# One barrier at stage ends, next norm's statistics per token tile, projection quarters behind the last products, ternary rounding on VectorE and ScalarE

**Profile.** The page is one execution under the profiler, slowest core; times in us unless marked ns, Lnnn a source line. Parts: engine busy times, 40 slices in busy tenths (PEclk is TensorE's granted clock), DMA queues, the critical chain, the costliest instruction groups (busy, mean ns, idle before and its releaser), DMA issues. The chain is left out here.

```text
span 1208.1 us, 18308 instructions
## 1 busy us (share of the span) xinstructions
PE 1119.0 (93%) x7376; PEld 843.7 (70%) x7382; DVE 552.8 (46%) x1120; ACT 457.1 (38%) x870; POOL 261.1 (22%) x241
## 2 busy tenths in 40 slices
PE   7999999999999999899999998997799986698958
PEld 5557777777777777678777886673477764578846
DVE  5003222222225453426474225767345556657678
ACT  4324333344543333321103222850345567145221
POOL 0001111000000000504335641962020000463253
PEclk9999999999999999999999999999899998799979
DMA  8023423142423332606422316340726442220031
GB/s 318 19 90 123 152 85 142 54 160 88 160 88 125 114 107 88 200 10 202 133 79 79 96 35 253 140 148 35 305 103 231 171 178 80 79 62 1 1 95 46
DMA packets 57844, 141.11 MB, mean 117 GB/s; under 512 B 5280, under 2 KB 14624, under 8 KB 53152
## 3 DMA queue, kind: packets, MB, share of 16 engines
q1 hardware_dynamic: 46816, 110.58, 26.8%
q10 hardware_dynamic: 10944, 29.36, 6.5%
HBM read 101.12 MB, written 38.80 MB: 116 GB/s over the span
## 5 line engine op out<-in xcount | busy, mean ns | idle before, releaser
L150 PE MATMUL bank<-ahead_ctx_hi,ahead_w_hi 128*128 128x512 f32 x384 | 160.5, 418 | 10.4 <-DVE ahead_w_lo L707 8.4
L150 PE MATMUL bank<-ahead_ctx_hi,ahead_w_lo 128*128 128x512 f32 x384 | 151.4, 394 | 0.0
L150 PE MATMUL bank<-ahead_ctx_lo,ahead_w_hi 128*128 128x512 f32 x384 | 151.1, 394 | 0.0
L736 DVE CUSTOM_DVE_ANT_0 xa_prob<-bank,xa_bias 128x512 f32<-128x512 f32 x64 | 41.7, 690 | 175.3 <-PE bank L548 165.4
L150 PEld LDWEIGHTS bank<-ahead_ctx_hi,ahead_w_hi 128*128 128x128 f32 x384 | 72.9, 190 | 55.9 <-issue 42.2
L150 PE MATMUL bank<-xa_wv_hi,ahead_ctx_hi 128*128 128x512 f32 x256 | 104.4, 408 | 0.0
L361 ACT ACTIVATE xa_v<-bank 128x512 f32<-128x512 f32 x64 | 38.3, 599 | 174.6 <-PE bank L150 174.6
L150 PE MATMUL bank<-xa_wv_lo,ahead_ctx_hi 128*128 128x512 f32 x256 | 101.2, 395 | 0.0
L150 PE MATMUL bank<-xa_wv_hi,ahead_ctx_lo 128*128 128x512 f32 x256 | 101.0, 394 | 0.0
L237 ACT ACTIVATE ahead_staging<-bank 128x512 f32<-128x512 f32 x64 | 38.0, 594 | 165.0 <-PE bank L150 161.2
L150 PEld LDWEIGHTS bank<-ahead_ctx_hi,ahead_w_lo 128*128 128x128 f32 x384 | 72.7, 189 | 16.1
(11 more groups left out here) (298 smaller groups left out, 2366.8 us busy)
## 6 DMA issues: line engine op xcount, KB each, us to landing
ahead_staging<-in_ff_w SPq DMA_DIRECT2D x32, 512.0 KB, 4.6
ahead_kv_d<-ahead_staging ACTq DMA_DIRECT2D x64, 256.0 KB, 2.0
xa_kv<-ahead_kv_d SPq DMA_DIRECT2D x8, 2048.0 KB, 8.0
xa_ctx_raw<-in_ctxT SPq DMA_DIRECT2D x32, 256.0 KB, 3.4
ahead_ctx_d<-ahead_ctx_hi SPq DMA_DIRECT2D x6, 1024.0 KB, 5.7
ahead_ctx_d<-ahead_ctx_lo SPq DMA_DIRECT2D x6, 1024.0 KB, 7.5
ahead_ctx_hi<-ahead_ctx_d ACTq DMA_DIRECT2D x6, 1024.0 KB, 6.0
ahead_ctx_lo<-ahead_ctx_d ACTq DMA_DIRECT2D x6, 1024.0 KB, 8.8
```

The costliest lines, as they stand in the source:

```text
L150: last = pe.matmul(out, lhsT[i], rhs[j], start=start and n == 0, stop=stop and n == 2)
L736: dve.tensor_tensor_reduce(prob[:, slot, :], core.bank[BS[r]][:, :], bias[:, :], -scale, 3.0e38, ALU.add, ALU.min, neg_max[:, slot:slot + ...
```

**Old kernel.**

| | before |
|---|---|
| median of 3 runs | 1210.91 us |
| profiled execution's own time | 1209.89 us |
| its span | 1208.1 us |
| PE busy | 1119.0 us (93%) |
| PE weight load busy | 843.7 us (70%) |
| DVE busy | 552.8 us (46%) |
| ACT busy | 457.1 us (38%) |
| POOL busy | 261.1 us (22%) |
| granted TensorE clock, mean | 0.976 |

**Reference program.**

```python
x = x + xattn0(ln(x), ctx)           # 16 heads of 64, 512 context keys per sequence
h = ln(x)
x = x + mixer(h)                     # ln, conv, ln, q/k/v with running sums, ln, gelu FFN 512-2048-512
x = x + bitlinear_ffn(ln(x))         # act_quant: clip(round(v * 127 / max|v|), -128, 127) / scale
x = x + xattn1(ln(x), ctx)           # 16 heads of 32
x = x + retention(ln(x))
x = channel_mix(ln(x))               # added to x
# _layernorm(x): (x - mean) / sqrt(var + 1e-5), per token over 512 features
```

**Change tried.** Semaphores of a stage that has just ended are not given to the next stage, and `close_stage` has no barrier of its own behind the clearing. At the end of the first attention, the mixer and the ternary stage, VectorE updates x tile by tile and computes the statistics of the next norm right behind each tile; the next stage begins with `normalise_tokens` alone. Filling work is moved from the start of the next stage behind the last product. In the first attention the last four groups hold four quarters each, one of them between transposes and values, two more stand before the last values, and the split of the outputs is done group by group; the transposes of z stand before the last of the first four value products, and the first chunk of the key weights is loaded in two halves. In the ternary stage ScalarE does the subtraction that ends the rounding, and GpSimd scales no pairs. The ends of the second attention and of retention change only by the barrier.

```diff
 def semaphores(core, tag, names):
-    got = [core.nc.alloc_semaphore(name=f"{tag}_{n}") for n in names.split()]
+    free = [n for n in core.nc.free_semaphores if n not in core.just_freed]
+    got = [core.nc.alloc_semaphore(name=f"{tag}_{n}", num=i) for n, i in zip(names.split(), free, strict=False)]
...
 def close_stage(core):
+    core.just_freed = {s.num for s in core.stage_semaphores}
     core.nc.clear_and_free_semaphores(core.stage_semaphores)
-    core.nc.all_engine_barrier()
     core.stage_semaphores = []
+class NextNorm:
...
+    def inverse(self, dve, t):
+        dve.wait_ge(self.std, t + 1)
+        dve.reciprocal(self.core.ln_rs[:, t:t + 1], self.core.ln_sd[:, t:t + 1]).then_inc(self.inv, 1)
+
+    def vector(self, dve, update, x_done):
+        core = self.core
+        for t in range(NT):
+            update(t)
+            dve.wait_ge(x_done, t + 1)
+            dve.bn_stats(core.ln_raw[:, t, :], core.x[:, t, :]).then_inc(self.part, 1)
+            dve.wait_ge(self.part, t + 1)
+            dve.bn_aggr(core.ln_mv[:, t, :], core.ln_raw[:, t, :]).then_inc(self.stats, 1)
+            if t:
+                self.inverse(dve, t - 1)
+        self.inverse(dve, NT - 1)
+
+    def scalar(self, act, t):
+        act.wait_ge(self.stats, t + 1)
+        act.activation(core.ln_sd[:, t:t + 1], core.ln_mv[:, t, 1:2], ACT.Sqrt, bias=core.const("eps")).then_inc(self.std, 1)
+
+def normalise_tokens(core, dve, dst, done):
+    for t in range(NT):
+        dve.tensor_scalar(dst[:, t, :], core.x[:, t, :], core.ln_mv[:, t, 0:1], core.ln_rs[:, t:t + 1],
+                          ALU.subtract, ALU.mult).then_inc(done, 1)
 # first attention
...
-            ahead_units = {self.LAST + 1: 1, self.LAST + 2: 1, self.LAST + 3: 1}
+            ahead_quarters = {G: (3, 1) for G in range(self.LAST, self.LAST + groups)}
...
-                    self.load_w(sp, self.w_k, wk_raw, wk_in, c)
+                    if c == 0:
+                        self.load_half(sp, self.w_k, wk_raw, wk_in[0], 1)
+                    else:
+                        self.load_w(sp, self.w_k, wk_raw, wk_in, c)
...
-                for u in range(nv // 2):
+                for u in range(nv // 2 - 1):
                     project_v0(u)
                 pe.wait_ge(x_in, 32)
                 pe.wait_ge(self.k_done, nk)
                 transpose_tokens(pe, core, ZT, z, z_done, zT_ps, zT_done)
+                project_v0(nv // 2 - 1)
...
-                        ahead.tensor(pe, AHEAD, 4 * ahead_units.get(G, 0))
+                        before, between = ahead_quarters.get(G, (0, 0))
+                        ahead.tensor(pe, AHEAD, before)
                         if G:
                             transposes(G - 1)
+                        ahead.tensor(pe, AHEAD, between)
...
                 transposes(ALL - 1)
+                ahead.tensor(pe, AHEAD, 2)
                 values(ALL - 1)
-                for ch in range(n_ch):
-                    pe.wait_ge(wo_lo_done, ch + 1)
-                    pe.wait_ge(o_lo_done, ch + 1)
-                    for t in range(NT):
-                        n = slice(t * P, (t + 1) * P)
+                for chs, t in tail_order(n_ch):
+                    n = slice(t * P, (t + 1) * P)
+                    for ch in chs:
...
+                ahead.tensor(pe, AHEAD, 2)
...
+                        if G > self.LAST + 1:
+                            split_out_hi(G - 2)      # and split_out_lo(G - 2) on VectorE
...
+                next_norm.vector(dve, update, y_done)
 # mixer
-            ahead.tensor(pe, AHEAD, 16)
+            ahead.tensor(pe, AHEAD, 12)
...
+                        if m == HC and t < NT - 1:
+                            last.then_inc(tile_ps, 1)
...
+            ahead.tensor(pe, AHEAD, END)             # END = 7
...
-            for t in range(NT):
-                dve.wait_ge(y_ps, HC)
+            def update(t):
+                dve.wait_ge(*((tile_ps, t + 1) if t < NT - 1 else (y_ps, HC)))
...
+            next_norm.vector(dve, update, y_done)
 # ternary stage
-        EARLY, PER_M, BETWEEN, LATE = 4, 3, (3, 1, 2), 3
+        EARLY, PER_M, BETWEEN, LATE, END = 16 - MIXER_END, 3, (3, 1, 2), 2, 1
+        WHOLE = HC - 4
...
-            ahead.tensor(pe, AHEAD, 4 * EARLY)
+            ahead.tensor(pe, AHEAD, EARLY)
...
-            for m in range(HC):
+            for m in range(WHOLE):
                 pe.wait_ge(hq_done, m // 2 + 1)
                 for t in range(NT):
-                    last = pe.matmul(core.bank[t][:, :], hq[:, m // 2 % 2, m % 2, t * P:(t + 1) * P], w2[:, m, :],
-                                     start=(m == 0), stop=(m == HC - 1))
+                    last = out_part(t, m)
                 last.then_inc(y_ps, 1)
                 if m < 4 * LATE:
                     ahead.tensor(pe, AHEAD, 1)
+            pe.wait_ge(hq_done, HC // 2)
+            for t in range(NT):
+                for m in range(WHOLE, HC):
+                    last = out_part(t, m)
+                last.then_inc(tile_ps, 1)
+            ahead.tensor(pe, AHEAD, 4 * END)
...
+            for j in range(HC // 2):                 # ScalarE
...
+                act.wait_ge(clip_done, j + 1)
+                if j >= 2:
+                    act.wait_ge(y_ps, 2 * (j - 1))
+                act.activation(hq[:, j % 2, :, :], h[:, 2 * j:2 * j + 2, :], ACT.Copy, bias=-ROUND).then_inc(hr_done, 1)
...
-            for j in range(1, HC // 2, 2):           # GpSimd
-                scale_pair(pool, j).then_inc(hs_odd, 1)
...
-            for j in range(HC // 2):
-                if j % 2:
-                    dve.wait_ge(hs_odd, j // 2 + 1)
-                else:
+            for j in range(HC // 2 + 1):
+                if j < HC // 2:
                     scale_pair(dve, j).then_inc(hs_done, 1)
-                    dve.wait_ge(hs_done, j // 2 + 1)
-                h2 = h[:, 2 * j:2 * j + 2, :]
-                dve.tensor_scalar(h2, h2, 127.0, -128.0, ALU.min, ALU.max).then_inc(clip_done, 1)
-                dve.wait_ge(clip_done, j + 1)
-                if j >= 2:
-                    dve.wait_ge(y_ps, 2 * (j - 1))
-                dve.tensor_scalar(hq[:, j % 2, :, :], h2, ROUND, -ROUND, ALU.add, ALU.add).then_inc(hq_done, 1)
+                    dve.wait_ge(hs_done, j + 1)
+                    h2 = h[:, 2 * j:2 * j + 2, :]
+                    dve.tensor_scalar(h2, h2, 127.0, ROUND, ALU.min, ALU.add).then_inc(clip_done, 1)
+                if j >= 1:
+                    dve.wait_ge(hr_done, j)
+                    q2 = hq[:, (j - 1) % 2, :, :]
+                    dve.tensor_scalar(q2, q2, -128.0, None, ALU.max).then_inc(hq_done, 1)
 # second attention
-                ahead.tensor(pe, AHEAD, 4 * ahead_early)     # 4 quarters
+                ahead.tensor(pe, AHEAD, EARLY[0])            # 6
                 transpose_tokens(pe, core, ZT, z, z_done, zT_ps, zT_done)
+                ahead.tensor(pe, AHEAD, EARLY[1])            # 2
```

More of the change, by code:

```diff
@@ L615, in split_w_hi @@
                     act.activation(hi[:, c, :], raw[:, c, :], ACT.Copy).then_inc(self.hi_done, 1)
-                for c in range(NC):
+                self.load_half(act, self.w_k, wk_raw, half_in, 0)
+                self.split_ctx_hi(act, 0, 0)
+                act.wait_ge(half_in, 16)
+                act.activation(self.wk_hi[:, 0, 0:512], wk_raw[:, 0, 0:512], ACT.Copy).then_inc(half_hi_done, 1)
+                act.wait_ge(wk_in[0], 16)
+                act.activation(self.wk_hi[:, 0, 512:], wk_raw[:, 0, 512:], ACT.Copy).then_inc(self.hi_done, 1)
+                for c in range(1, NC):
                     self.split_ctx_hi(act, 0, c)
@@ L627, in _ @@
                 act.wait_ge(self.lo_done, 2 * NC)
-                for u in range(nv // 2):
+                for u in range(nv // 2 - 1):
                     self.copy_v(act, V0[u % 2], 0, u)
-                for c in (0, 1):
-                    self.split_ctx_hi(act, 1, c)
                 for t in range(NT):
@@ L636, in _ @@
                                    ACT.Copy).then_inc(zT_done, 1)
+                self.copy_v(act, V0[(nv // 2 - 1) % 2], 0, nv // 2 - 1)
+                for c in (0, 1):
+                    self.split_ctx_hi(act, 1, c)
                 for ch in range(n_ch):
@@ L657, in copy_probT, with split_out_hi @@
                         act.activation(probT[:, r, :], core.bank[BT[n % 2]][:, :], ACT.Copy).then_inc(pT_done, 1)
+                def split_out_hi(G):
+                    act.wait_ge(s_done, per_ch * (G + 1))
+                    act.wait_ge(o_done, G + 1)
+                    for ch in range(2 * (G % groups), 2 * (G % groups) + 2):
+                        act.activation(o_hi[:, ch, :], q_all[:, ch, :], ACT.Copy).then_inc(o_hi_done, 1)
                 def copy_projection(b, kind, i):
@@ L684, in _ @@
                 copy_probT(ALL - 1)
[L685 to L688, removed]
+                for G in (ALL - 2, ALL - 1):
+                    split_out_hi(G)
+                for t in range(NT):
```

(20 more changed lines are left out.)

114 lines of the change are left out of this document (76 added, 38 removed).

**Predicted.** TensorE bounds the kernel, busy 1119.0 of 1208.1 us, so only 89 us of idle time and lower-clock time can be won. The terms sum to about 13 us saved: 1198 us, range 1190 to 1206.

**Effect.** Faster: a run takes 1.7% less time than it did.

| | before | changed |
|---|---|---|
| median | 1211.63 us (4 runs) | 1189.58 us (4 runs, 1188.37 to 1191.02) |
| ratio, 95% interval | | 0.9828 (0.981 to 0.9846) |
| profiled execution: time, span | 1209.89, 1208.1 us | 1191.02, 1189.2 us |
| PE busy | 1119.0 us | 1117.5 us |
| PE idle (span less busy) | 89.1 us | 71.7 us |

The kernel got 22 us faster; 13 us were forecast. The median lies 0.4 us under the low end of the range; by the ratio, 0.9828 of the 1210.91 us that stood before the forecast, it is 1190.1 us, at that end. The profiled execution is the slowest of the four and shows 18.9 us of it: 17.4 us less idle TensorE and 1.5 us less busy time for the same products. In a second profile of the changed kernel the busy time is 1111.0 us and the idle time 72.6 us.

A forecast was written before the change was run, and what follows sets the result against it.

The forecast's parts named there:

- Stage ends: Ends of first attention, mixer and ternary stage: gaps of about 3, 1.5, 3 us, saving 2 us; two later ends 1 us.
- Waits of the values: First attention: 5.5 us of waits for transposed probabilities; quarters in between should take 3.5 us of them.
- Transposes of z and the output split: Moved transposes in both attentions give 2.5 us; the output split at the first attention's end, slow clock included, gives 2.5.
- First load: Kernel start: loading the first weights in halves gives 1 us of the 8.4 us wait.
- Rounding: Ternary stage: 2 of the 4.6 us wait for rounded features go; last two pairs wait together for one ScalarE round.
- Clock: Time at the lower clock can be won; a slow clock counted within the output split's 2.5 us, no separate size.
- Given back: Second attention: with less filling work it returns about 1 us of the gain.
- strongest way to the other side: Longer VectorE tails leave three gaps near 5 us, PE restarts slowly, rounding starves the last product: 1214 us; slower 0.04.

**Why the prediction was right in direction and too small.**

The main cause of the measured 22 us is that TensorE, the busiest engine (93% of the span before), waits less: its idle time fell from 89.1 to 71.7 us with the same products. The forecast said that only idle time and time at the lower clock could be won, and that held. Its sum of 13 us, down to 1198 us, was too small; 1189.6 us were measured, at the low end of its range. Some words first: a quarter is a piece of filling work for TensorE, 0.7 us of a later stage's products that can stand anywhere; the filled stage ends are those of the first attention, the mixer and the ternary stage. By term:

- **Stage ends.** The forecast gave the three filled stage ends 2 us and two later ones 1 us. Measured: 9.8 to 4.4 us at the three, and about 1 us at the others. The step that was sized wrongly is the handover between two stages. VectorE's tail of updates and statistics was expected to take 7.5 us and took 6.8 to 7.1; products and quarters were expected to cover 5.5, 7 and 5.3 us of it and covered 5.4, 6.8 and 5.3. The gaps foreseen, 3, 1.5 and 3 us, leave some 0.9 us on top for the handover, with half the barrier taken as saved; it took 0.3 to 0.5, and the gaps came to 1.7, 0.4 and 2.3 us. Of the 1.20 us from VectorE's last instruction to its next, 0.53 us were left with the second barrier alone taken away, and 0.32 with the whole change. That barrier alone gave 0.994 of the time before (0.9916 to 0.9963), and some 3 us less waiting at stage ends.
- **What closed the gaps was not what the change puts forward.** A kernel with neither the early statistics nor the quarters behind the last products, but with one barrier and x updated tile by tile behind products that finish tile by tile, had gaps of 1.3 us at all three ends and ran at 0.981 of the time before, the same as the full change (0.983 and 0.981 in two sessions). The early statistics alone, without quarters to hide them, were 10 to 12 us slower than that (0.991). The quarters alone, with the norm back at the start, showed no gain either (0.985). The two parts pay for each other. The forecast saw the longer tail but not that the pair was worth nothing that these runs can tell, with intervals of 2 to 4 us to either side.
- **Waits of the values.** In the first attention the product with the values waits for a copy of the transposed probabilities. 3.5 us were forecast and 5.3 gained (5.5 to 0.2 us). With the quarter between transposes and values taken away again, five waits of 0.7 us came back; the time was 4 us up (0.985 beside 0.981), not clear of noise.
- **Transposes of z and the output split.** 5 us were forecast together for moving the transposes of the normed x and for splitting the first attention's outputs group by group. The waits fell by 3.9 and 1.1 us, as forecast. Put back one by one they brought 2.7 and 1.1 us of waiting and no change of time outside the measurement's interval; the slow clock that the forecast counted behind the output split did not come back with it.
- **First load.** 1 us of the 8.4 us at the start was forecast from loading the first weights in two halves; 0.4 came (8.0 us).
- **Rounding.** 2 us were forecast, by counting the rounds through ScalarE. The wait fell from 4.6 to 2.1 us, but it also moves by itself: it was 2.8 us with the barrier alone changed. With the whole old rounding put back the kernel lost 6 to 8 us (0.988). The step that was missed: VectorE's clip and round of 128x1024 took 2.7 to 2.9 us each while GpSimd multiplied and 0.7 us without, in the kernel before too, and TensorE waited for them. In the run with the old rounding half clock followed; in the profile of the kernel before it did not.
- **Clock.** The forecast priced half clock in one place only. Before, five stretches of 3.4 us in the filled stages and at the second attention's first scores ran at 1.2 GHz, in each of which a busy TensorE loses 1.7 us; four of those places now stay at 2.4 GHz, and one stretch is new, behind the longer wait before the mixer's convolution. This is the rest of the 22 us, as far as the records show it: busy time fell by 1.5 us in one profile of the changed kernel and by 8 us in another. Over all runs of one session the mean granted clock was 0.975 before (eleven runs) and 0.981 after (five); an estimate from these means, for a TensorE busy throughout, is 8 us at most of the 24 us between their medians.
- **Given back.** 1 us was foreseen for a thinner second attention. It can't be seen among its waits for keys and values, which vary by 2 us between runs. What did come back is 2.2 us before the mixer's convolution, where VectorE waits for a transfer that its next step does not need, 0.8 us at the ternary stage's start, and 0.6 us in the first attention for a transfer of the filling work's weights. The first is 3.2 us too, behind ScalarE, in the kernel with neither early statistics nor quarters behind the products, so the four quarters taken from the mixer's start may have a share in it, which no run separates. With VectorE's wait for the transfer moved and filling put into the gaps left, the kernel ran at 0.976 (1181.9 us), 5 us faster than the change.

The forecast's strongest way to the other side, gaps near 5 us with half clock behind each, is what the kernel without quarters behind its products showed: gaps of 5.2, 4.9 and 3.1 us, with half clock behind the first two. It still beat the kernel before, at 0.991 of its time.

How the 22 us divide among the parts is known only by these single edits; their effects don't add up, since each wait can also decide on the clock behind it, and runs of one kernel differ by 3 us or more.

**What to carry to other kernels.**

Ahead of a stage end, first let the last product finish tile by tile so that the update of each tile runs under the next one (gaps of 1.3 us here in place of 3 and more); statistics moved in front of the barrier must be hidden by work that is then missing at the start of the next stage, so count both sides. Where one engine is busy for 93% of the time, small waits of 0.7 us on the copies between its own products, each with a place where filling work fits, are worth as much as the large gaps: 5.3 us of waiting here, beside 5.4 at the stage ends. Before giving a second elementwise engine half the work, look at what the first one's instructions take while the second one runs.

**What the runs showed of the hardware.**

- VectorE's tensor_scalar on 128x1024 fp32 took 2.73 to 2.85 us while GpSimd ran a tensor_tensor multiply of the same shape (a median of 2.82 us), and 0.69 us alone. Each held instruction lasted about as long as one of GpSimd's, as if it had to wait that one out. The Trainium skill says so in "SBUF — State Buffer", section "SBUF: two separate sides": the pair of ports that the two engines share is "an exclusive lock", held for a whole instruction. The trace agrees, with 2.78 against 0.68 us.
- The granted clock of TensorE stood at half or at full in the stretches read here, and fell behind waits of 1 to 4 us in stretches that were otherwise nearly full. The Trainium skill, "TensorE: Matmul & The Clock Gate", section "What's actually happening", names the same two levels, 1.2 and 2.4 GHz, chosen by how busy the engine has been; the trace agrees, with 0.76 over 7 us behind the waits and 1.00 where they were filled. Not every wait did it: with the output split put back at the end of the first attention, the 1.1 us wait ahead of its last product left the clock at 2.4 GHz. And the same kernel with the same waits had a mean clock of 0.977 in one profile and 0.981 in another.
- A second barrier of all engines between two stages cost 0.7 to 0.8 us: with it alone taken away, VectorE's pause at the ternary stage's end went from 1.20 to 0.53 us and the three waits of TensorE fell by 2.2 us together; put back into the changed kernel, it raised them by 2.4 us.
